# The value product of heads 2 and 3 moves behind all four score products (attention layer inside a two-layer kernel)

## The chip, the cores and the metric

The kernel runs on one core of a Trainium2 chip. The metric is the device time of one execution in microseconds. Engines are named as in the profile: PE (TensorE, the matmuls), PEld (its weight loads), DVE (VectorE), ACT (ScalarE), POOL (GpSimd), SP (SyncE, which here only issues transfers).

## The reference

Four residual blocks over an input of 4 batches x 256 rows x 512 columns, in float32. The change is in the third, the second attention layer: 32 query heads of 128, 8 key/value heads, so each key/value head ("group") serves four query heads.

```python
def _L1_attn_ref(x, Wq, Wk, Wv, Wo):          # NUM_HEADS 32, NUM_KV_HEADS 8, HEAD_DIM 128
    q = einsum('bth,oh->bto', x, Wq)          # split in heads; k and v the same with Wk, Wv
    q = q * cos + _rotate_half(q) * sin
    k = k * cos + _rotate_half(k) * sin
    scores = einsum('bkgtd,bksd->bkgts', qg, k) * scale
    scores = where(causal, scores, -inf)
    attn = softmax(scores, axis=-1)
    out = einsum('bkgts,bksd->bkgtd', attn, v)
    return einsum('bto,ho->bth', out, Wo)
x = x + layernorm(L0_attn(layernorm(x)))
x = x + layernorm(L0_ffn(layernorm(x)))
x = x + layernorm(_L1_attn_ref(layernorm(x)))   # the layer of this change
x = x + layernorm(_L1_ffn_ref(layernorm(x)))
```

## The kernel before

Every matmul is written as three (`split_product`, lines 177 to 179): each operand is held as a high and a low part, and high x high, low x high and high x low are summed in PSUM.

The attention layer works in 32 **units** u = 4g + b, one for each group g (0 to 7) and batch b (0 to 3). Groups 1 to 6 are one hardware loop, groups 0 and 7 are written out before and after it. Each engine runs its own function `step(g, b, ...)` once per unit, and the four functions are hand-ordered lists that meet only at semaphores. In a step, PE works on three units at once: it finishes unit u-1, does the attention of unit u, and projects keys, values and queries for unit u+1. Its order before the change, with the short names used below:

- S0 S1: the scores of heads 0 and 1 of unit u, into two score banks
- V1: the value product of heads 2 and 3 of unit u-1 (`prob_v(pe, u - 1, pb, 1)`), carried over from the unit before
- KV: key and value projection of unit u+1 (24 matmuls of 256 columns)
- S2 S3: the scores of heads 2 and 3, into the same two score banks, once DVE has masked S0 and S1
- Q0: first half of the query projection of u+1; T0 T1: transposes of the normalised probabilities of heads 0 and 1; Q1: second half; TV: transposes of v
- O0: output projection of unit u-1, first 128 rows; T2 T3; O1: its second 128 rows
- V0: the value product of heads 0 and 1 of unit u.

V0 and V1 write the same single PSUM bank, `BO`. It is emptied by a copy on ACT (`act_o`, line 1633, oT_hi<-bank) and then a subtraction on DVE (`dve_o`, line 1760, oT_lo<-bank,oT_hi), so `prob_v` waits for the emptying of the product before it:

```python
        if (p or past(u, 1)):
            pe.wait_ge(o_lo, u * 2 + p)
```

In the step of unit u these copies stand twice: `act_o`/`dve_o` for V0 at the very end, and those for V1 of unit u-1 near the start of the next step, on ACT between the exponentials of heads 0, 1 and `act_kv`, on DVE between the masks of heads 0, 1 and `dve_k_cos`.

Other lines that the prediction touches: `act_kv` copies v and the two halves of k out of PSUM (lines 1598, 1590, 1591) and starts, in this order, `dve_k_cos` (1705) with `pool_k` (1889), the second pair of masks (1744), the second pair of exponentials (1624), `act_k_hi` (1603), `act_q` (1590, 1591, q_rot<-bank) and `dve_q_cos` (1720), which PE awaits before O0 and O1 (`wait_q_left`), since O0 and O1 write the banks that the queries stood in. `dve_inverse` is the RECIPROCAL of line 1752; `pool_norm` (1901) scales the probabilities ahead of T0 to T3. `act_kvw` and `dve_kvw` (1574, 1699) split the next group's key/value weights in every unit with b = 2; `pool_wo` (1885) splits the output weights and lies in the first part of units with b = 1; `pool_qw` (1881) lies there in units with b = 3. Units 1, 30 and 31 also carry layer norms of neighbouring layers (`BATCH_NORM_STATS2`) on DVE. Unit 31 has nothing left to project.

Of the kernel before, what the change touches and what calls it, by code (L numbers as in the profile page):

```python
# [1316 lines left out]
def layer1_attention(nc, dram, keep, stream, XT, acc, ps, consts, tail, room):  # L1317
# [140 lines left out]
    def prob_v(pe, u, b, p):  # L1458
        n = b % 2
        pe.wait_ge(pT_lo, u * HG + 2 * p + 2)  # L1460
        if p == 0:
            pe.wait_ge(v_lo, u + 1)
        if (p or past(u, 1)):
            pe.wait_ge(o_lo, u * 2 + p)
        hs = slice(2 * p, 2 * p + 2)
        for kb, cols, qs in ((0, slice(0, 2 * P), slice(0, TB)), (1, slice(2 * P, SW), slice(P, TB))):
            last = split_product(pe, heads(BO)[:, :, qs], (v[n][0][:, kb, :], v[n][1][:, kb, :]),
                                 (pT[0][:, hs, cols], pT[1][:, hs, cols]), kb == 0, kb == 1)
        last.then_inc(pv_done, 1)
# [23 lines left out]
    def tensor(pe):  # L1493
        tail["pe_wo"](pe)
        for t in range(2 * BT):
            stream.turn(pe, 0, t, FIRST_BANKS[t])
        pe.wait_ge(stream.lo_out, BT)
        pe.wait_ge(kvw_lo, 1)
        project_kv(pe, 0, 0)
        tail["pe_x1T"](pe)  # L1500
        for t in range(2 * BT, NT - BT):
            stream.turn(pe, 0, t, FIRST_BANKS[t])
        pe.wait_ge(qw_lo, 2)
        pe.wait_ge(stream.lo_out, 2 * BT)
        project_q(pe, 0, 0, 0)
        project_q(pe, 0, 0, 1)
        tail["pe_ffn"](pe)
        turn_v(pe, 0, 0)
        pe.wait_ge(stream.lo_out, NT - BT)

        def step(g, b, before, after):
            u, nb, pb = g * NB + b, (b + 1) % NB, (b - 1) % NB
            scores(pe, u, b, 0)
            scores(pe, u, b, 1)
            if before:
                prob_v(pe, u - 1, pb, 1)
            if after:
                if nb == 0:
                    pe.wait_ge(kvw_lo, g + 2)
                if isinstance(g, int) and g == 0 and b == 2:  # L1520
                    pe.wait_ge(stream.lo_out, NT)
                project_kv(pe, u + 1, nb)
            scores(pe, u, b, 2)
            scores(pe, u, b, 3)
            if after:
                if nb == 0:
                    pe.wait_ge(qw_lo, g * 2 + 3)
                project_q(pe, u + 1, nb, 0)
            turn_prob(pe, u, b, 0)
            turn_prob(pe, u, b, 1)  # L1530
            if after:
                if nb == 0:
                    pe.wait_ge(qw_lo, g * 2 + 4)
                project_q(pe, u + 1, nb, 1)
                turn_v(pe, u + 1, nb)
            if before:
                wait_q_left(pe, u, after, 0)
                if pb == 0:
                    pe.wait_ge(wo_lo, g + 1)
                project_out(pe, u - 1, pb, 0)  # L1540
            turn_prob(pe, u, b, 2)
            turn_prob(pe, u, b, 3)
            if before:
                wait_q_left(pe, u, after, 1)
                project_out(pe, u - 1, pb, 1)
            done, rnd = finishing(g, b)
            if done is not None:
                stream.turn(pe, rnd, done * BT, BM[0])
            prob_v(pe, u, b, 0)
            if done is not None:  # L1550
                pe.wait_ge(stream.lo_out, rnd * NT + done * BT + 1)
                stream.turn(pe, rnd, done * BT + 1, BM[0])

        over_groups(pe, step)
        prob_v(pe, U - 1, NB - 1, 1)
        pe.wait_ge(added, U * 2 - 2)
        project_out(pe, U - 1, NB - 1, 0)
        project_out(pe, U - 1, NB - 1, 1)
# [72 lines left out]
    def act_o(act, u, b, p):  # L1631
        act.wait_ge(pv_done, u * 2 + p + 1)
        act.activation(oT[0][:, 2 * p:2 * p + 2, :], heads(BO), ACT.Copy).then_inc(o_hi, 1)  # L1633

    def scalar(act):
        tail["act_wo_out"](act)
        act_kvw(act, 0)
        for t in range(2 * BT):
            stream.hi(act, 0, t, FIRST_BANKS[t])
        act_qw(act, 0, 0)  # L1640
        act_qw(act, 0, 1)
        tail["act_x1T"](act)
        for t in range(2 * BT, NT - BT):
            stream.hi(act, 0, t, FIRST_BANKS[t])
        act_kv(act, 0, 0)
        act_k_hi(act, 0, 0)
        act_q(act, 0, 0, 0)
        act_q_hi(act, 0, 0, 0)
        act_q(act, 0, 0, 1)
        act_q_hi(act, 0, 0, 1)  # L1650
        tail["act_ffn_out"](act)
        act_v_hi(act, 0, 0)
        act.wait_ge(*tail["ffn_over"])
        act_wo(act, 0)

        def step(g, b, before, after):
            u, nb, pb = g * NB + b, (b + 1) % NB, (b - 1) % NB
            if b == 3 and more(g):
                act_qw(act, g + 1, 1)
            act_exp(act, u, b, 0)  # L1660
            act_exp(act, u, b, 1)
            if before:
                act_o(act, u - 1, pb, 1)
            if after:
                act_kv(act, u + 1, nb)
            act_exp(act, u, b, 2)
            act_exp(act, u, b, 3)
            if after:
                act_k_hi(act, u + 1, nb)
                if b == 2 and more(g):  # L1670
                    act_kvw(act, g + 1)
                act_q(act, u + 1, nb, 0)
            act_pT(act, u, b, 0)
            act_pT(act, u, b, 1)
            if after:
                act_q_hi(act, u + 1, nb, 0)
                act_q(act, u + 1, nb, 1)
                act_q_hi(act, u + 1, nb, 1)
                act_v_hi(act, u + 1, nb)
            act_pT(act, u, b, 2)  # L1680
            act_pT(act, u, b, 3)
            done, rnd = finishing(g, b)
            if done is not None:
                stream.hi(act, rnd, done * BT, BM[0])
            act_o(act, u, b, 0)
            if done is not None:
                stream.hi(act, rnd, done * BT + 1, BM[0])
            if b == 0 and past(g, 1):
                act_wo(act, g)
            if b == 2 and more(g):  # L1690
                act_qw(act, g + 1, 0)

        over_groups(act, step)
        act_o(act, U - 1, NB - 1, 1)

# [78 lines left out]
    def vector(dve):  # L1774
# [29 lines left out]
        def step(g, b, before, after):  # L1804
# [11 lines left out]
            if rnd == 1:  # L1816
                stream.post_apply(dve, 0, done)
                stream.add(dve, 0, done)
            if before:
                dve_o(dve, u - 1, pb, 1)  # L1820
            if after:
                dve_k_cos(dve, u + 1, nb)
            dve_inverse(dve, u, b, 0)
# [2 lines left out]
            if after:  # L1826
                dve_k_add(dve, u + 1, nb)
                dve_k_lo(dve, u + 1, nb)
            dve_inverse(dve, u, b, 1)
            if b == 2 and more(g):  # L1830
                dve_kvw(dve, g + 1)
            if done is not None:
# [421 lines left out]
```

## Time and profile before

| | |
|---|---|
| median of 3 runs | 1199.25 us (1197.17 to 1200.18) |
| the profiled execution | 1199.91 us, its span 1198.1 us |
| PE busy | 90% of the span (DVE 62%, ACT 51%, POOL 52%) |
| attention layer | from 301 us to about 993 us of the span |
| stretch of units 3 to 29 | 371 us to 937 us, some 20.8 to 21.4 us a unit |

The span runs from the first to the last instruction; the small rest of the execution's time lies around it. PE is the engine that is nearly always busy in the attention layer, so a unit's length is the sum of PE's matmuls and the gaps between them. Ends of matmuls are modelled in the trace, so gaps are read from starts.

### The profile page before, as it was taken

The numbers are of one execution on the slowest core, as the hardware profiler recorded it, in microseconds if no ns is written. First come the engines' busy times: TensorE is split into PE (matmuls) and PEld (weight loads), VectorE is DVE, ScalarE is ACT, GpSimd is POOL, SyncE is SP. The second block draws the span as 40 slices with busy tenths as digits, with TensorE's granted clock in tenths as the row PEclk, the third lists the DMA queues.
The fourth block names the chain that finished last, engine by engine and source line by source line (L and its number), as shares of the span: only waits on it lengthen the run. The fifth ranks groups of instructions, "written<-read, shape, count | busy, mean of one in ns | idle before, by whom it ended". The sixth has DMA issues, their size and how long they took to land.

```text
span 1198.1 us, 22841 instructions
## 1 busy us (share of the span) xinstructions
PE 1080.1 (90%) x7400; PEld 936.2 (78%) x7400; DVE 739.8 (62%) x2271; ACT 616.9 (51%) x1463; POOL 621.0 (52%) x720
## 2 busy tenths in 40 slices
PE   4678897786799999999999999999999978999995
PEld 3356675555689998989989999999989856888884
DVE  3778787757666666565566656565665775433446
ACT  3468776743556665656666565666666531111110
POOL 1589798854535344534544454453445424544444
PEclk9799999987899999999999999999999988999998
DMA  7111212021001011001101110010100100111101
GB/s 256 59 62 42 64 47 62 2 102 53 36 2 54 1 37 54 35 0 53 35 0 53 35 47 6 35 53 0 35 0 2 53 1 27 53 54 53 53 1 70
DMA packets 36920, 50.38 MB, mean 42 GB/s; under 512 B 4835, under 2 KB 26225, under 8 KB 35827
## 3 DMA queue, kind: packets, MB, share of 16 engines
q1 hardware_dynamic: 36240, 49.27, 12.2%
q8 instruction: 34, 0.56, 0.2%
q10 hardware_dynamic: 614, 0.29, 0.1%
q14 instruction: 32, 0.26, 0.1%
HBM read 44.10 MB, written 5.24 MB: 41 GB/s over the span
## 4 chain that ended last, share of the span: by engine, by line
PE 61%; DVE 8%; ACT 4%; issue 4%; POOL 1%; DVEq 0%; ACTq 0%; POOLq 0%
PE bank L177 20%; PE bank L178 19%; PE bank L179 19%; PE bank L1455 2%; ACT prob L1624 1%; DVE q_sum L1725 1%; DVE q_sum L1720 1%; ACT q_rot L1591 1%; ACT q_rot L1590 1%; DVE pT_lo L1756 1%; DVE turn_tok L1243 1%; DVE post_six L1225 1%; DVE XT_lo L1313 1%; DVE pre_six L1225 1%; DVE acc L1243 0%
## 5 line engine op out<-in xcount | busy, mean ns | idle before, releaser
L177 PE MATMUL bank<-XT_hi,w_hi 128*128 128x256 f32 x768 | 221.6, 288 | 3.8 <-DVE XT_lo L1313 3.8
L178 PE MATMUL bank<-XT_lo,w_hi 128*128 128x256 f32 x768 | 218.3, 284 | 0.0
L179 PE MATMUL bank<-XT_hi,w_lo 128*128 128x256 f32 x768 | 218.1, 284 | 0.0
L177 PEld LDWEIGHTS bank<-XT_hi,w_hi 128*128 128x128 f32 x768 | 147.1, 192 | 4.0 <-DVE XT_lo L1313 4.0
L1624 ACT ACTIVATE prob<-prob,neg_max 128x128 f32<-128x128 f32 (+1 forms) x256 | 113.3, 444 | 67.6 <-DVE neg_max L1744 67.6
L179 PEld LDWEIGHTS bank<-XT_hi,w_lo 128*128 128x128 f32 x768 | 146.7, 191 | 0.0
L178 PEld LDWEIGHTS bank<-XT_lo,w_hi 128*128 128x128 f32 x768 | 146.7, 191 | 0.0
L1901 POOL TENSOR_SCALAR prob<-prob,row_inv 128x128 f32<-128x128 f32 (+1 forms) x256 | 137.3, 554 | 4.9 <-DVE row_inv L1752 4.9
L1893 POOL TENSOR_TENSOR q_rot<-q_rot,sin 128x512 f32<-128x512 f32 x64 | 82.3, 1287 | 86.7 <-ACT q_rot L1591 86.7
L1889 POOL TENSOR_TENSOR k_rot<-k_rot,sin 128x256 f32<-128x256 f32 x32 | 23.6, 738 | 177.0 <-ACT k_rot L1591 177.0
L425 POOL TENSOR_TENSOR prob_lo<-prob,prob_hi 128x768 f16<-128x768 f32 x64 | 105.1, 1645 | 15.9 <-ACT prob_hi L576 15.9
L177 PE MATMUL bank<-wo_hi,oT_hi 128*128 128x512 f32 x256 | 107.4, 419 | 5.1 <-DVE q_sum L1720 3.1
L1613 ACT ACTIVATE q_hi<-q_sum 128x512 fp32r<-128x512 f32 x64 | 40.5, 633 | 120.2 <-DVE q_sum L1725 120.2
L179 PE MATMUL bank<-wo_hi,oT_lo 128*128 128x512 f32 x256 | 101.6, 397 | 0.0
L178 PE MATMUL bank<-wo_lo,oT_hi 128*128 128x512 f32 x256 | 101.2, 395 | 0.0
L736 DVE CUSTOM_DVE_ANT_0 scrap<-bank,causal 128x128 bf16<-128x128 f32 (+1 forms) x256 | 77.2, 350 | 20.8 <-PE bank L943 20.7
L1760 DVE TENSOR_TENSOR oT_lo<-bank,oT_hi 128x512 fp32r<-128x512 f32 x64 | 44.2, 690 | 70.3 <-ACT oT_hi L1633 70.3
L2066 DVE TENSOR_TENSOR h<-bank,act_gate 128x512 f32<-128x512 f32 x22 | 15.2, 691 | 106.0 <-PE bank L179 106.0
L2048 ACT ACTIVATE act_gate<-bank 128x512 f32<-128x512 f32 x22 | 13.1, 597 | 128.7 <-PE bank L179 128.7
L568 ACT ACTIVATE prob<-bank 128x512 f32<-128x512 f32 (+1 forms) x128 | 57.3, 486 | 41.3 <-PE bank L966 40.4
L1744 DVE CUSTOM_DVE_ANT_0 prob<-bank,causal 128x128 f32<-128x128 f32 (+1 forms) x256 | 75.9, 352 | 1.2 <-issue 0.5
L177 PE MATMUL bank<-k_hi,q_hi 128*128 128x128 f32 (+1 forms) x256 | 71.2, 278 | 1.7 <-DVE neg_max L1744 1.7
(195 smaller groups left out, 3219.0 us busy)
## 6 DMA issues: line engine op xcount, KB each, us to landing
wo_raw<-in_wo_dram SPq DMA_DIRECT2D x9, 1024.0 KB, 4.8
ffn_raw<-in_ffn_w_dram SPq DMA_DIRECT2D x11, 768.0 KB, 4.3
w_raw<-in_w_dram SPq DMA_DIRECT2D x8, 1024.0 KB, 6.2
q_aug<-q_bounce SPq DMA_DIRECT2D x112, 64.0 KB, 2.1
w_raw<-in_w_dram SPq DMA_DIRECT2D x8, 512.0 KB, 4.2
q_bounce<-q_stage SPq DMA_DIRECT2D x16, 192.0 KB, 2.0
X<-in_x_dram SPq DMA_DIRECT2D x4, 512.0 KB, 9.1
out_dram<-X SPq DMA_DIRECT2D x8, 256.0 KB, 2.0
```

The lines of the kernel that those rows point to most:

```text
L177: pe.matmul(out, lh, rh, start=first, stop=False)
L178: pe.matmul(out, lh, rl, start=False, stop=False)
L179: return pe.matmul(out, ll, rh, start=False, stop=last)
L425: pl.tensor_tensor(prob_lo[:, p % 4, :], prob[:, p % 3, :], prob_hi[:, p % 4, :], ALU.subtract).then_inc(lo_out, 1)
L568: act.activation(prob[:, p % 3, cols], ps[bank][:, 0:width], ACT.Exp, scale=SC0).then_inc(done, 1)
L736: dve.tensor_tensor_reduce(scrap[:, x, c0:c1], ps[x][:, c0:c1], causal[:, 2 * P - (c1 - c0):2 * P], -1.0, 3e38, ALU.add, ALU.min, neg_max[ ...
L1613: act.activation(q[b % 2][0][:, 2 * p:2 * p + 2, :], q_sum[:, :, :], ACT.Copy).then_inc(q_hi, 1)
L1624: act.activation(prob[:, h, c0:c1], prob[:, h, c0:c1], ACT.Exp, bias=neg_max[:, h, qb:qb + 1], scale=-1.0, accum_out=row_sum[:, h, qb:qb + ...
L1744: dve.tensor_tensor_reduce(prob[:, h, c0:c1], ps[BS[h % 2]][:, c0:c1], causal[:, 2 * P - (c1 - c0):2 * P], -SC1, 3e38, ALU.add, ALU.min, n ...
L1760: dve.tensor_tensor(oT[1][:, 2 * p:2 * p + 2, :], heads(BO), oT[0][:, 2 * p:2 * p + 2, :].bitcast(F32), ALU.subtract).then_inc(o_lo, 1)
L1893: pl.tensor_tensor(q_rot[:, :, :], q_rot[:, :, :], over_pair(sin), ALU.mult).then_inc(q_sin, 1)
L1901: pl.tensor_scalar(prob[:, h, c0:c1], prob[:, h, c0:c1], row_inv[:, h, qb:qb + 1], 1.0, ALU.mult, ALU.mult)\
```

## The change

In all steps three lines move and nothing is added or taken away: on PE, V1 of the unit before goes from behind S1 to behind S3, on ACT its copy goes from behind the first pair of exponentials to behind the second pair, and on DVE its subtraction goes from ahead of `dve_k_cos` to behind the second `dve_inverse`.

```diff
@@ tensor
             scores(pe, u, b, 0)
             scores(pe, u, b, 1)
-            if before:
-                prob_v(pe, u - 1, pb, 1)
             if after:
...
                 project_kv(pe, u + 1, nb)
             scores(pe, u, b, 2)
             scores(pe, u, b, 3)
+            if before:
+                prob_v(pe, u - 1, pb, 1)
@@ scalar
             act_exp(act, u, b, 1)
-            if before:
-                act_o(act, u - 1, pb, 1)
             if after:
                 act_kv(act, u + 1, nb)
             act_exp(act, u, b, 2)
             act_exp(act, u, b, 3)
+            if before:
+                act_o(act, u - 1, pb, 1)
@@ vector
-            if before:
-                dve_o(dve, u - 1, pb, 1)
             if after:
                 dve_k_cos(dve, u + 1, nb)
             dve_inverse(dve, u, b, 0)
...
             dve_inverse(dve, u, b, 1)
+            if before:
+                dve_o(dve, u - 1, pb, 1)
```

On PE, at the end of S3 in unit 1 (k and q are the score operands, pT and v those of the value product, XT and w those of the projection), the change puts these six matmuls, and takes the same six away from behind S1:

```order
 L178 MATMUL bank<-k_1_lo,q_1_hi 128x256
 L179 MATMUL bank<-k_1_hi,q_1_lo 128x256
+L177 MATMUL bank<-pT_hi,v_0_hi 128x512
+L178 MATMUL bank<-pT_lo,v_0_hi 128x512
+L179 MATMUL bank<-pT_hi,v_0_lo 128x512
+L177 MATMUL bank<-pT_hi,v_0_hi 128x2x128
+L178 MATMUL bank<-pT_lo,v_0_hi 128x2x128
+L179 MATMUL bank<-pT_hi,v_0_lo 128x2x128
 L177 MATMUL bank<-XT_hi,w_hi 128x256
 L178 MATMUL bank<-XT_lo,w_hi 128x256
```

So KV now follows S1 directly, and V1 stands between S3 and Q0.

On ACT, the same unit in the changed kernel, from the copies of k to those of q:

```order
L1598 ACTIVATE vT<-bank 128x256
L1590 ACTIVATE k_rot<-bank 64x256
L1591 ACTIVATE k_rot<-bank 64x256
L1624 ACTIVATE prob,row_sum<-prob,neg_max 128x128
L1624 ACTIVATE prob,row_sum<-prob,neg_max 128x256
L1624 ACTIVATE prob,row_sum<-prob,neg_max 128x128
L1624 ACTIVATE prob,row_sum<-prob,neg_max 128x256
L1633 ACTIVATE oT_hi<-bank 128x512
L1603 ACTIVATE k_0_hi<-k_sum 128x256
L1590 ACTIVATE q_rot<-bank 64x512
```

Line 1633 stood ahead of line 1598 before, and now stands between the exponentials and the copies of k and q.

On DVE, the end of the same stretch in a unit with b = 2, where the split of the next weights (line 1699) follows:

```order
 L1714 TENSOR_TENSOR k_1_lo<-k_sum,k_1_hi 128x256
 L1752 RECIPROCAL row_inv<-row_sum 128x4
+L1760 TENSOR_TENSOR oT_lo<-bank,oT_hi 128x512
 L1699 TENSOR_TENSOR w_lo<-w_raw,w_hi 128x4x256
 L1720 TENSOR_TENSOR q_sum<-bank,cos 128x512
```

Line 1760 came from ahead of line 1705, and now stands ahead of line 1720, for which O0 waits. The queues of POOL and SP are as before.

## Rows read from the trace of the kernel before

**Rows 1.** The page, busy time and share of the span
```profile
PE 1080.1 (90%) x7400; PEld 936.2 (78%) x7400; DVE 739.8 (62%) x2271; ACT 616.9 (51%) x1463; POOL 621.0 (52%) x720
```

**Rows 2.** Waits of PEld, 372 to 940 us: total, times, longest
```profile
PEld bank L177 <- issue: 6.7, 22, 0.3
PEld bank L177 <- DVE q_sum L1720: 3.4, 6, 0.6
PEld bank L177 <- DVE oT_lo L1760: 1.5, 6, 0.2
```

**Rows 3.** Timeline of PE in unit 28: start us, duration us, instruction
```profile
896.07 0.28 PE L178 MATMUL bank<-k_lo,q_hi 128*128 128x256 f32 x1
896.19 0.28 PE L179 MATMUL bank<-k_hi,q_lo 128*128 128x256 f32 x1
896.60 0.47 PE L177 MATMUL bank<-pT_hi,v_hi 128*128 128x512 f32 x1
896.91 0.40 PE L178 MATMUL bank<-pT_lo,v_hi 128*128 128x512 f32 x1
...
897.73 0.28 PE L177 MATMUL bank<-XT_hi,w_hi 128*128 128x256 f32 x1
...
911.86 0.47 PE L177 MATMUL bank<-wo_hi,oT_hi 128*128 128x512 f32 x1
```

**Rows 4.** Timeline of DVE in unit 28; in brackets the idle time before
```profile
895.76 0.69 DVE L1760 TENSOR_TENSOR oT_lo<-bank,oT_hi 128x512 fp32r<-128x512 f32 x1 [0.54 <-ACT oT_hi L1633]
...
902.34 0.17 DVE L1752 RECIPROCAL row_inv<-row_sum 128x4 f32<-128x4 f32 x1
...
906.52 0.69 DVE L1720 TENSOR_TENSOR q_sum<-bank,cos 128x512 f32<-128x512 f32 x1 [0.73 <-ACT q_rot L1591]
...
910.68 0.69 DVE L1720 TENSOR_TENSOR q_sum<-bank,cos 128x512 f32<-128x512 f32 x1 [0.54 <-ACT q_rot L1591]
```

**Rows 5.** Timeline of ACT in unit 28
```profile
898.81 0.58 ACT L1633 ACTIVATE oT_hi<-bank 128x512 fp32r<-128x512 f32 x1
900.78 0.38 ACT L1598 ACTIVATE vT<-bank 128x256 f32<-128x256 f32 x1 [1.39 <-PE bank L179]
...
904.85 0.40 ACT L1603 ACTIVATE k_hi<-k_sum 128x256 fp32r<-128x256 f32 x1
905.27 0.60 ACT L1590 ACTIVATE q_rot<-bank 64x512 f32<-64x512 f32 x1
```

**Rows 6.** Timelines of POOL and PE, units 28 and 29 (b = 0, 1)
```profile
902.04 0.74 POOL L1889 TENSOR_TENSOR k_rot<-k_rot,sin 128x256 f32<-128x256 f32 x1 [10.80 <-ACT k_rot L1591]
...
918.43 4.60 POOL L1885 TENSOR_TENSOR wo_lo<-wo_raw,wo_hi 128x2048 fp32r<-128x2048 f32 x1 [6.42 <-ACT wo_hi L1587]
...
923.69 1.81 POOL L1901 TENSOR_SCALAR prob<-prob,row_inv 128x128 f32<-128x128 f32 x4
...
925.62 0.82 PE L1455 MATMUL bank<-ident_sb,prob 128*128 128x128 f32 x6
```

**Rows 7.** Timelines of DVE and PE in unit 26 (b = 2)
```profile
864.05 1.23 DVE L1699 TENSOR_TENSOR w_lo<-w_raw,w_hi 128x1024 fp32r<-128x1024 f32 x1 [0.44 <-ACT w_hi L1574]
...
870.20 0.50 PE L177 MATMUL bank<-wo_hi,oT_hi 128*128 128x512 f32 x1 [0.32 <-DVE q_sum L1720]
```

**Rows 8.** Timelines of DVE and PE in unit 1
```profile
317.01 4.99 DVE L1725 TENSOR_TENSOR q_sum<-q_sum,q_rot 128x512 f32<-128x512 f32 x1 [0.68 <-POOL q_rot L1893]
...
323.30 0.42 DVE L1734 TENSOR_TENSOR v_lo<-bank,v_hi 128x256 fp32r<-128x256 f32 x1
...
325.39 0.77 PE L177 MATMUL bank<-pT_hi,v_hi 128*128 128x512 f32 x1 [7.00 <-DVE oT_lo L1760]
```

**Rows 9.** Timeline of DVE in unit 30
```profile
949.62 0.68 DVE L1720 TENSOR_TENSOR q_sum<-bank,cos 128x512 f32<-128x512 f32 x1
```

**Rows 10.** Timelines of ACT and PE in unit 31
```profile
970.43 0.49 ACT L1624 ACTIVATE prob<-prob,neg_max 128x256 f32<-128x256 f32 x1
...
970.99 0.78 PE L177 MATMUL bank<-wo_hi,oT_hi 128*128 128x512 f32 x1
```

## The prediction

> **What bounds the kernel now.** Start with the page: PE is busy for 90% of the span and no other engine above 62% [rows 1], so I look for gaps on PE, in the attention layer, where all edits are. The list of PE's waits shows almost nothing in the steady part, which would end the case; but the list of its weight loads for 372 to 940 us shows 28 short waits, 6.7 + 1.5 = 8.2 us in all, 22 called "issue" and 6 "DVE oT_lo", beside six of 3.4 us in all for DVE q_sum [rows 2]. Twenty-eight is one for each of units 3 to 30. The next view is the timeline of one of them. In unit 28 the last score matmul starts at 896.19, 0.12 behind the one before it (the row at 896.07), so the next could start at 896.31; V1 starts at 896.60: a gap of 0.29 [rows 3]. What ends it is read on DVE: the subtraction that empties the bank behind V0 runs from 895.76 to 896.45, and V1 starts 0.15 after that [rows 3, 4]. In unit 1, where the same wait lasts 7.00 us [rows 8], PE also starts 0.15 after that subtraction has ended. So V0, the copy on ACT and the subtraction on DVE take longer than S0 and S1, and PE waits for its single output bank in every unit. After the gap the first matmul takes 0.47 instead of 0.40 [rows 3]: 0.07 more.
>
> **The change part by part.** The six matmuls of V1 are the same ones, so no work goes or comes; only what waits on what.
>
> *The wait for the bank.* In the changed order KV and S2, S3 stand between V0 and V1, over 4 us more. The subtraction has long ended, so the 0.29 and the 0.07 go: about 0.37 a unit. Six units at the head of a loop pass have a somewhat smaller gap (the difference between 28 x 0.31 and the 8.2 of [rows 2]); I count 0.31 for these. For units 3 to 29: 21 x 0.37 + 6 x 0.31 = 9.6 us.
>
> *Does another wait take its place?* S2 needs the mask of head 0. ACT's o copy at 898.81 stands behind both first exponentials and so behind both masks [rows 5]; S2 would start at 896.31 + 24 x 0.12 (KV) = 899.2. No wait. O0 needs V1's copies: in the new order they end near 906, and O0, whose 12 matmuls and six transposes lie ahead of the row at 911.86, starts at 908.5. No wait.
>
> *The chain to q_cos.* This is where the moved copies can hurt. From KV's end run k's copies, masks, exponentials, k_hi, the q copies and q_cos, which O1 waits for. V1 no longer stands ahead of KV, so KV ends earlier against the start of the unit: by V1's own 1.13 (896.60 to 897.73) and the gap of 0.29, 1.42 in all [rows 3]. ACT sits idle 1.39 ahead of k's copies, PE being the one it awaits [rows 5], and loses the o copy there, so all of it passes on. Then the o copy (0.58) stands ahead of k_hi: net 0.84 earlier. The q copies begin 0.64 earlier, as Q0's end is next to bind (it moves by only 0.37, and lies about 0.3 ahead of the row at 905.27). On DVE the o subtraction occupies the 0.73 that DVE idled ahead of q_cos [rows 4, 5]; in sequence it costs 0.61 and fits. So q_cos of both halves come 0.64 earlier while PE comes 0.37 earlier. O1's slack was 911.86 minus 911.37 (910.68 + 0.69), 0.49 [rows 3, 4], and grows. No loss. If that cover were gone, O1 would wait for up to 0.8 a unit (a rival, below).
>
> *Units with b = 2.* There DVE also splits weights for 1.23, and O1 waits for q_cos: 0.32 by PE's row, 3.4 us / 6 = 0.57 by the weight loads, which see all of it [rows 2, 7]. Here the subtraction does lengthen the chain: the split could start 0.84 earlier, but DVE, idle 0.44 ahead of it [rows 7], is now busy for 0.61, so it starts 0.67 earlier (0.84 - 0.61 + 0.44). PE comes to O1 0.37 earlier, so 0.30 of the 0.57 goes beside it. Units 6 to 26: 6 x 0.30 = 1.8 us. Bounds: nothing, and the whole 0.57 (3.4 us). In unit 2 the bank wait is absent, so only q_cos's gain counts: 0.3 us.
>
> *Units with b = 1.* POOL's long split runs from 918.43 to 923.03, then come k's product and the scaling, which ends at 925.50; the transposes begin at 925.62 and the second one, 0.28 later, needs that end [rows 6]. This chain hangs on V0, not on KV, so it does not move while PE comes 0.37 earlier: I take 0.07 lost in each of 7 units, 0.5 us; at most the whole 0.37 (2.6 us).
>
> A rule bears on these units. The DVE reciprocal ahead of the second masks, and these masks, come to lie under POOL's 4.60 us split. In the trace a RECIPROCAL at 902.34 took its usual 0.17 inside a POOL TENSOR_TENSOR (902.04 to 902.78) [rows 4, 6], and the masks read PSUM: no wait, as summed. The Trainium skill, SBUF — State Buffer, section "Who interferes with whom", says that DVE and GpSimd share a pair of ports as an exclusive lock, taken by a DVE instruction with two SBUF inputs or in a 2-port mode; the 4.99 us of an addition of two SBUF tensors, seven times its usual 0.69, agrees [rows 8]. By this rule the reciprocal, with one SBUF input, would be held only if it ran in a 2-port mode.
>
> *Unit 1.* PE waits 7.00 us until 325.39 for the subtraction; the addition of 4.99 holds up all of DVE [rows 8]. In the new order PE waits for v_lo instead, which KV needs: it ends at 323.72 [rows 8], so KV starts at about 323.9. KV and S2, S3 then run while DVE works off its queue. KV's end moves by about 2.6, but k_cos by only 2.0 (DVE is busy until then), less 0.53 for the o copy and 0.61 for the subtraction: 0.9 is left at q_cos, which O0 then waits for. Gain 0.9 us; bounds 0 and the 1.5 by which PE alone would move.
>
> *Unit 30.* A layer norm (2.1 us on DVE) sits between the second reciprocal and q_cos, and O0 already waits for q_cos (949.62 + 0.68) [rows 9]: zero slack, on a chain with the subtraction newly in it. The chain's head cannot use KV's lead, since ACT is busy with exponentials until 942.1: it gains the o copy's 0.5, pays it back later, and pays 0.61 on DVE. Loss 0.65 us.
>
> *Unit 31.* No projections cover anything. The last exponential ends at about 970.9, O0 starts at 970.99 [rows 10]. With the subtraction gone from ahead of it the first reciprocal and the exponentials end 0.6 earlier, 970.3; then the o copy (0.6) and the subtraction (0.7) and 0.15: O0 at 971.75. Loss 0.75 us. V1 itself only moves from one idle gap of PE to another.
>
> *Sum.* -9.6 - 1.8 - 0.3 + 0.5 - 0.9 + 0.65 + 0.75 = **-10.7 us**. The profiled execution, 1199.91 with a span of 1198.1, would become 1189.2 with a span of 1187.4; it lies 0.66 above the median shown, so for the median: 1199.25 - 10.7 = **1188.5 us**, ratio 0.991.
>
> **The rivals.**
> - *The wait comes back elsewhere, no change (1199).* PE would lose the 0.37 again at S2, O0 or O1. For it: O1 waits in b = 2 units now, and q_cos is the next thing to bind. Against: the slack of 0.49 and masks 1.6 us early. Chance 0.06.
> - *Slower, by the copies in the q chain.* Place: ACT between the exponentials and k_hi, DVE ahead of q_cos, 0.58 + 0.61 = 1.19. It decides where the chain's head moves by less than 1.19 - 0.49 = 0.7; I have 1.42. If the head did not move at all, O1 would come 0.7 later in 27 units: +19 us, 1218. For it: in units 30 and 31 just this happens. Against: ACT's 1.39 idle [rows 5]. Chance 0.03.
> - *The port lock holds the reciprocal in b = 1 units.* It would wait from about 1.2 us earlier until 923.03; q_cos turns from 0.64 earlier to about 0.4 later and O1 takes back PE's 0.37 in 7 units: 2.6 us less gain, 1191. For it speaks only that these two have not been seen side by side for so long. By the Trainium skill, in the section named above, it would need the 2-port case. Chance 0.05.
> - *A partial gain*: the O1 waits of b = 2 stay whole, unit 1 gives nothing and the ends cost double: 10.7 - 1.8 - 1.2 - 1.4 = 6.3, 1193. Chance 0.06.
>
> **How the numbers follow.** The forecast as summed has 0.80. A change of this kernel is told from none at about 0.3%, 3.6 us. Faster by more than that takes in the forecast, the port rival and the partial gain: 0.91; same 0.06; slower 0.03. Range: upwards the b = 1 bound, the partial gain and half of the spread of the runs: 1193.5. Downwards the O1 waits vanish (another 1.6) and the ends cost nothing (1.4): 1185.5.
>
> **What the profile after would show.** V1 behind S3 and KV 0.12 after S1's last matmul, with no 0.29 gap; the 28 short weight-load waits gone; a plain unit at about 20.45 us instead of 20.82; k_hi following an o copy without idle; O1 in b = 2 units waiting about 0.27 instead of 0.57; unit 1's long wait shorter by 1.5 but PE waiting near 1 us ahead of O0; O0 of units 30 and 31 later against their starts. I am wrong if plain units stay at 20.8 us, and too low if O0 or O1 of plain units get an idle time ahead of them.

## The result: faster by 1.2%, and more than forecast

The changed kernel takes 1185.88 us (median of 4 runs, 1180.49 to 1190.48) against 1198.94 us for the kernel before (4 runs, 1197.17 to 1200.18): a ratio of 0.9882 [0.9844, 0.9919]. On the 1199.25 us of the prediction that is 1185.1 us, 14.2 less, where 10.7 less were forecast, and a little under the low end of the range, 1185.5. The profiled execution took 1190.48 us with a span of 1188.7 us; it is the longest of the four, which matters below. Two of the 11 runs of the kernel before that stand beside after_third and o_behind_split were slow (1369.69 and 1533.32 us, at a granted clock of 0.74 and 0.65) and are left out of those two ratios.

On the page of the profile after, PE is busy 4.6 us less than in [rows 1], although it executes the same 7400 matmuls; the other half of the 9.4 us by which the two spans differ is idle time of PE. How the 4.6 us divide isn't shown: the first matmul behind each gap became shorter by 0.07 us, and the other layers have their own spread, told below.

```profile
PE 1075.5 (90%) x7400; PEld 934.9 (79%) x7400; DVE 737.5 (62%) x2271; ACT 617.4 (52%) x1463; POOL 623.3 (52%) x720
```

The waits of the weight loads in the same stretch of units, 372 to 928 us (total, times, longest), answer to [rows 2]. All three lines of that group, 11.6 us together, are gone, and there is one new one, of 1.3 us, for the scaling on POOL:

```profile
PEld bank L1455 <- POOL prob L1901: 1.3, 7, 0.4
```

The timeline of PE in unit 28 (it starts at 883.59) answers to [rows 3]. The first matmul of KV stands 0.12 behind the last one of S1, and the first of V1 0.12 behind the last of S3, at 0.40 us instead of 0.47:

```profile
884.85 0.28 PE L179 MATMUL bank<-k_hi,q_lo 128*128 128x256 f32 x1
884.97 0.28 PE L177 MATMUL bank<-XT_hi,w_hi 128*128 128x256 f32 x1
...
889.08 0.28 PE L179 MATMUL bank<-k_hi,q_lo 128*128 128x256 f32 x1
889.20 0.40 PE L177 MATMUL bank<-pT_hi,v_hi 128*128 128x512 f32 x1
```

Where the time came from is counted from start to start of the units (the first matmul of S0), a column for each b, and from the last unit's start to the first matmul of the layer behind. "After" is the trace of this result; the second and third column are other executions of the same kernel, from the experiments below. "Forecast" is the prediction's terms put in the same rows.

| difference to before, us | forecast | after | after_again | after_third |
|---|---|---|---|---|
| 14 units with b = 0 or 3 (3 to 28) | -4.8 | -4.32 | -4.33 | -4.33 |
| 7 units with b = 1 (5 to 29) | -2.1 | -1.33 | -2.05 | -2.09 |
| 6 units with b = 2 (6 to 26) | -4.0 | -5.61 | -5.56 | -5.57 |
| unit 1 | -0.9 | -1.40 | -1.35 | -1.40 |
| unit 2 | -0.3 | -0.22 | -0.25 | -0.23 |
| unit 30 | +0.65 | +0.14 | +0.16 | +0.13 |
| unit 31 to the next layer | +0.75 | +1.68 | -0.76 | -0.79 |
| sum | -10.7 | -11.06 | -14.10 | -14.28 |

The second trace of the kernel before differs from the first by 0.1 us in this sum. Two of the three traces after give the 14 us of the medians. The trace of the result gives only 11.06, and its layer also begins 1.2 us later (302.37 us for 301.14), in code that the change doesn't touch. Such spread ahead of the layer is found in all kernels here: this start lies between 295.8 and 302.7 us, and in the stretch from 60 to 120 us, for one, the granted clock was 1.00 in the trace before, 0.94 in this one and 0.91 in after_again.

### The profile page after: what moved, and what is told of

Same layout as the page of the kernel before. It is cut to its first block, busy times and chain, and to the rows that moved or that the text cites. A ratio compares the mean times of both kernels' runs of the same rounds, so it can differ in the third digit from the quotient of the medians.

```text
span 1188.7 us, 22841 instructions
## 1 busy us (share of the span) xinstructions
PE 1075.5 (90%) x7400; PEld 934.9 (79%) x7400; DVE 737.5 (62%) x2271; ACT 617.4 (52%) x1463; POOL 623.3 (52%) x720
## 4 chain that ended last, share of the span: by engine, by line
PE 66%; DVE 7%; ACT 2%; issue 2%; POOL 2%; DVEq 0%; ACTq 0%; POOLq 0%
PE bank L177 21%; PE bank L178 21%; PE bank L179 21%; PE bank L1455 3%; DVE turn_tok L1243 1%; DVE q_sum L1725 1%; DVE post_six L1225 1%; ACT prob L1624 1%; DVE XT_lo L1313 1%; POOL prob L1901 1%; PE bank L1434 1%; DVE pre_six L1225 1%; DVE acc L1243 0%; POOL q_rot L1893 0%; DVE ln_six L133 0%
## 5 line engine op out<-in xcount | busy, mean ns | idle before, releaser
L177 PE MATMUL bank<-XT_hi,ffn_w_hi 128*128 128x512 f32 x176 | 70.4, 400 | 1.9 <-DVE XT_lo L1313 1.9
```

Of the source, the lines that this page charges most:

```text
L177: pe.matmul(out, lh, rh, start=first, stop=False)
```

## Experiments

All ratios are to the kernel before on the same chip. Diffs are against the changed kernel.

### after_again, before_again and after_third: the two kernels unaltered

> The changed kernel once more, unaltered. Its profiled execution gained 11.1 us inside the second attention layer (from the first scores of unit 0 to the first gate/up matmul), close to the 10.7 forecast, but the median of its four runs lay 13 to 14 us below the kernel before, and these runs spread over 10 us (1180.5 to 1190.5) where those of before spread over 3. Theory A: the change gives about 11 us and the rest is the run-to-run spread of the first layer and its clock, which the change does not touch: then over more runs the ratio comes nearer 0.991 (0.989 to 0.992), this trace has again 680.0 to 681.0 us in the second attention layer, and the stretches ahead of it and behind it differ from the first trace by microseconds. Theory B: the changed kernel has a further real gain of 3 us: the ratio stays at 0.988 and the layer itself is at 677 to 678 us.

> The kernel before once more, unaltered, against itself: what two sets of runs of one kernel differ by, and a second trace of it. Theory A (the change gives 11 to 14 us inside the layer, the rest of the spread comes from stretches that it does not touch): units 3 to 29 take 565.3 us again to within 0.5, while the stretch from unit 31 to the first gate/up matmul (31.73 us in the first trace) and the first 301 us differ by 1 to 4 us. Theory B (the kernel before is steady and only the changed one varies): both within 0.3 us of the first trace. Ratio 0.998 to 1.002.

> The changed kernel a third time. Two traces of it have 554.1 and 553.4 us in units 3 to 29 (before: 565.3 twice) and 33.41 and 30.97 us from unit 31 to the first gate/up matmul (before: 31.73 twice). Theory: the change takes 11.3 to 11.9 us in units 3 to 29 in every execution, and the last stretch takes one of two lengths by whether the half clock falls on O0. So 553.3 to 554.2 us, and either 30.8 to 31.1 or 33.2 to 33.6; ratio to before 0.9875 to 0.990. Rival: the last stretch varies freely, then it is somewhere else.

| | median us (runs) | kernel before, median us (runs) | ratio | span us |
|---|---|---|---|---|
| after_again | 1184.03 (6) | 1195.71 (12) | 0.9886 [0.9856, 0.9916] | 1184.3 |
| after_third | 1183.27 (6) | 1198.19 (11) | 0.9881 [0.9854, 0.9907] | 1181.3 |
| before_again | 1198.91 (12) | 1199.41 (17) | 1.0004 [0.9990, 1.0019] | 1196.7 |

The ratio of the changed kernel comes out at 0.988 or 0.989 each time. In after_again and after_third the attention layer takes 677.5 and 677.3 us, which was theory B of after_again: the further 3 us lie inside this layer and aren't spread of the others. The kernel before takes 565.3 us in units 3 to 29 in both its traces, as expected. The traces are the last columns of the table above: everything repeats to 0.1 us but two rows, the units with b = 1 and the last unit.

### v1_behind_kv: V1 behind KV, ahead of S2

```diff
                 project_kv(pe, u + 1, nb)
+            if before:
+                prob_v(pe, u - 1, pb, 1)
             scores(pe, u, b, 2)
             scores(pe, u, b, 3)
-            if before:
-                prob_v(pe, u - 1, pb, 1)
```

`act_o` goes behind `act_kv` and `dve_o` behind `dve_inverse` 0 in the same way.

> V1 stands behind KV and ahead of S2, its ACT copy behind the copies of k and v, its DVE subtraction behind the first reciprocal. Bank theory: all that V1 needs is more time behind V0 than S0 and S1 give, 0.29 us more; KV gives 2.85. Then plain units are as long as in the changed kernel, 20.46 to 20.50 us, with no gap ahead of V1. The o copy on ACT now lies in idle time ahead of the second exponentials, so units 30 and 31 lose nothing against the kernel before: the layer at 678.5 to 679.5 us, 1 to 2 us better than the changed kernel, ratio about 0.990. Rival: what helps is that V1 lies behind S3, by the lead that it gives to the masks of heads 2 and 3; then plain units come out between 20.5 and 20.8 and the O1 wait in units with b = 2 is back at 0.3 or more.

Measured: 1186.05 us, 0.9913 [0.9884, 0.9942]. Units with b = 0 or 3 take 20.46 us, as in the changed kernel (20.47 to 20.49): for the bank it is enough that KV stands between V0 and V1. Units with b = 2 take 20.78, not 20.49, and these six waits are all that the weight loads have between 372 and 928 us:

```profile
PEld bank L177 <- DVE q_sum L1720: 1.7, 6, 0.3
```

So with the copies in this place the wait for q_cos is halved, and in the place of the change it is gone. That the change took the whole of it isn't owed to the bank. The timeline of DVE in unit 26 (S0 at 844.29) shows what is lost here: the subtraction now stands ahead of the masks of heads 2 and 3, and the first of these starts 6.88 us behind S0.

```profile
850.28 0.17 DVE L1752 RECIPROCAL row_inv<-row_sum 128x4 f32<-128x4 f32 x1
850.56 0.69 DVE L1760 TENSOR_TENSOR oT_lo<-bank,oT_hi 128x512 fp32r<-128x512 f32 x1
851.17 0.28 DVE L1744 CUSTOM_DVE_ANT_0 prob<-bank,causal 128x128 f32<-128x128 f32 x1
```

In the changed kernel the same mask follows the reciprocal directly, 6.10 behind S0 (unit 26, S0 at 842.63):

```profile
848.62 0.17 DVE L1752 RECIPROCAL row_inv<-row_sum 128x4 f32<-128x4 f32 x1
848.73 0.29 DVE L1744 CUSTOM_DVE_ANT_0 prob<-bank,causal 128x128 f32<-128x128 f32 x1
```

Of these 0.78 us the o copy gives back 0.48 on ACT, where it no longer stands ahead of k_hi, and the second q_cos starts 0.29 later (16.11 behind S0 for 15.82): just the 0.29 by which the unit is longer. The wait of the recorded rival came, but not for its reason: V1 ahead of S2 is not what holds the masks, as S2 has ended at 6.14. The other expectation missed in part. Unit 30 lost 0.36 us against the kernel before, more than in the changed kernel (0.14), and the layer, 677.9 us, is no better than the changed kernel's 677.5 and 677.3. Its last unit, 29.25 us, is the shortest of all; it comes back under unit 31.

### pe_only and copies_only: each half of the change alone

pe_only keeps the new order on PE and puts the copies back:

```diff
             act_exp(act, u, b, 1)
+            if before:
+                act_o(act, u - 1, pb, 1)
             if after:
                 act_kv(act, u + 1, nb)
...
+            if before:
+                dve_o(dve, u - 1, pb, 1)
             if after:
                 dve_k_cos(dve, u + 1, nb)
```

> Only PE's part of the change: V1 behind S3, both copies at their old places, ahead of the copies of k and v. ACT then stands at the o copy until V1 has ended, 6.7 us into the unit instead of 2.8, and with it the copies of k, the second masks and exponentials, and q_cos. Chain theory: k's copies start at about 7.4 us instead of 5.9 (before) or 4.5 (changed), T0 and T1 wait about 1.2 us for the normalised probabilities, and a plain unit takes 21.6 to 22.0 us; 27 units: 1220 to 1232 us, ratio 1.018 to 1.028. Rival (the place of the copies is of no account, PE alone sets the pace): plain units at 20.5, ratio 0.991.

copies_only keeps the new places of the copies and puts `prob_v` back behind S1.

> Only the ACT and DVE parts of the change: V1 at its old place behind S1, with the wait for the bank, its copies behind the second exponentials and behind the second reciprocal. This prices the moved copies alone. The gap ahead of V1 stays at 0.29. k_hi comes 0.48 later (one o copy) and q_cos about 0.5 later, against a slack of 0.49 at O1 less the time from its end to O1: plain units 20.82 to 20.95 us. In units with b = 2 the whole 0.6 comes through: 22.0 us instead of 21.4. Sum 4 to 8 us slower than before, ratio 1.003 to 1.007. If the copies are free wherever they stand: ratio 1.000.

pe_only: 1234.09 us, 1.0308 [1.0271, 1.0346], more than the 1.018 to 1.028 expected; units with b = 1 or 3 take 21.98 us instead of 20.82, as expected, but those with b = 0 take 22.12 and those with b = 2 22.95 instead of 21.42. The timeline of ACT in its unit 28 (S0 at 928.18) shows the copy for V1 ahead of those of k, and so behind the end of S3:

```profile
935.05 0.60 ACT L1633 ACTIVATE oT_hi<-bank 128x512 fp32r<-128x512 f32 x1 [2.88 <-PE bank L179]
935.54 0.38 ACT L1598 ACTIVATE vT<-bank 128x256 f32<-128x256 f32 x1
```

ACT, which in the changed kernel copies v 4.42 us behind S0 (888.01 - 883.59), does it 7.36 behind it here. The chain from there reaches POOL's product for k at 936.81, and the scaling behind it now makes PE wait twice in one unit, at T0 and T1:

```profile
938.41 0.55 PE L1455 MATMUL bank<-ident_sb,prob 128*128 128x128 f32 x3 [0.55 <-POOL prob L1901]
...
939.44 0.55 PE L1455 MATMUL bank<-ident_sb,prob 128*128 128x128 f32 x3 [0.49 <-POOL prob L1901]
```

This is the slower rival's kind of loss, a late head of the chain, at a place that the rival hadn't named: T0 and T1 and not O1.

copies_only: 1209.27 us, 1.0092 [1.0057, 1.0126], more than the 1.003 to 1.007 expected. Its waits of weight loads, 372 to 928 us, show the wait for the bank as it was, and the wait for q_cos at O0 or O1 more than doubled against the 3.4 us of [rows 2]:

```profile
PEld bank L177 <- DVE q_sum L1720: 7.4, 18, 0.6
PEld bank L177 <- issue: 6.4, 21, 0.3
PEld bank L177 <- DVE oT_lo L1760: 1.5, 6, 0.2
```

Units with b = 0 lose 0.35 us on average, with b = 2 0.47, the others 0.12; units 3 to 29 together 6.9. In unit 26 the second q_cos starts 17.24 us behind S0 (859.48) here, and 16.75 behind it (852.70) in the kernel before:

```profile
876.72 0.69 DVE L1720 TENSOR_TENSOR q_sum<-bank,cos 128x512 f32<-128x512 f32 x1 [0.54 <-ACT q_rot L1591]
```
```profile
869.45 0.69 DVE L1720 TENSOR_TENSOR q_sum<-bank,cos 128x512 f32<-128x512 f32 x1 [0.54 <-ACT q_rot L1591]
```

So the two copies in the q chain together cost 0.49 us and not the 1.19 of their durations. ACT's copy costs 0.48 (k_hi starts 10.45 behind S0 for 9.97), and the subtraction fits into DVE's idle time. This run is the case that the slower rival priced, the head of the chain not moving at all: 0.7 us in each of 27 units, 19 us. It lost 6.9. The gain needs both halves, and is no sum of them (+3.1% and +0.9% make -1.2%).

### last_unit_old: unit 31 alone in the old order

```diff
             scores(pe, u, b, 1)
+            if before and not after:
+                prob_v(pe, u - 1, pb, 1)
...
-            if before:
+            if before and after:
                 prob_v(pe, u - 1, pb, 1)
```

and the same for the copies, with the subtraction behind `dve_inverse` 0.

> The changed kernel, but in unit 31, which has no projections, V1 stands behind S1 again, with the o copy ahead of the second exponentials and the subtraction behind the first reciprocal. Theory: the change loses there because O0 follows the second exponentials, the o copy and the subtraction (PE waited 1.36 and 0.38 us for it in the two traces). Then O0 has no idle time for that subtraction, and the stretch from unit 31 to the first gate/up matmul takes 29.0 to 30.0 us as in v1_behind_kv, 1 to 4 us less than in the two traces of the changed kernel; units 1 to 29 as in those; the layer at 675.5 to 677 us, ratio to before 0.986 to 0.989. Rival (that stretch is set by the granted clock alone): it comes out anywhere between 31.0 and 33.5 as in the changed kernel.

Measured: 1184.48 us, 0.9884 [0.9861, 0.9908], span 1178.9 us: the same as the changed kernel within the intervals. The stretch from unit 31 to the next layer was expected at 29.0 to 30.0 us and took 30.78. In its trace O0 of unit 31 starts 9.37 us behind S0, against 9.97 before and 10.74 or 10.75 in two traces after. The layer's end comes 30.78 us behind S0, against 30.97 and 30.94. So 1.37 us won at O0 leave under 0.2 at the end; what takes them is told under unit 31 below.

### wo_early and both: the output weights' split ahead of unit 0

```diff
         pl.memset(acc[:, :, :], 0.0).then_inc(acc_zero, 1)
+        pool_wo(pl, 0)
...
-            if b == 0:
+            if b == 0 and past(g, 1):
                 pool_wo(pl, g)
```

"both" has this and last_unit_old.

> The changed kernel, but POOL splits the output weights of group 0 ahead of unit 0's work instead of behind it. Theory: the one long wait of the layer, in unit 1 (7.00 us before, 5.38 us in the changed kernel, for v_lo), is DVE's addition of two SBUF tensors standing still for 4.3 us beside POOL's 4.5 us split. With the split elsewhere the addition takes 0.69 us, KV of unit 1 waits about 1 us instead of 5.4, and TensorE keeps its full clock there: units 0 and 1 together 42 to 43 us instead of 47.6 (unit 0 loses 0.5 to 1 us, since its first scaling starts later). Ratio to before 0.984 to 0.987. Rival (DVE's queue with the layer norms is what holds unit 1): the addition is short but units 0 and 1 still take over 46 us.

> The two together, last_unit_old and wo_early. They touch different stretches, so the gains add: the layer at 671 to 673 us, 19 to 21 us below the kernel before, ratio 0.981 to 0.984. If the early split only moves the hold-up to the layer norms of units 1 and 2, no more than last_unit_old: 0.986 to 0.989.

Measured: wo_early 1180.49 us, 0.9850 [0.9831, 0.9868]; both 1180.26 us, 0.9845 [0.9827, 0.9863]. These are the fastest kernels of the study, and not told apart from each other: the ratio of "both" lies outside the 0.981 to 0.984 expected, so last_unit_old added nothing measurable on top of wo_early, as it had added nothing alone. Unit 1 falls from 31.90 us to 27.77. In the changed kernel POOL's split and DVE's addition start within 0.1 us of each other and end within 0.6:

```profile
318.24 4.99 DVE L1725 TENSOR_TENSOR q_sum<-q_sum,q_rot 128x512 f32<-128x512 f32 x1 [0.68 <-POOL q_rot L1893]
...
318.16 4.52 POOL L1885 TENSOR_TENSOR wo_lo<-wo_raw,wo_hi 128x2048 fp32r<-128x2048 f32 x1
...
325.00 0.58 PE L177 MATMUL bank<-XT_hi,w_hi 128*128 128x256 f32 x1 [5.38 <-DVE v_lo L1734]
```

In wo_early the split runs long ahead of it, the same addition takes 0.69, and the wait of PE goes from 5.38 to 1.26. Units 0 and 1 together take 43.6 us, where 42 to 43 were expected, for 47.6 in the changed kernel:

```profile
313.54 0.69 DVE L1725 TENSOR_TENSOR q_sum<-q_sum,q_rot 128x512 f32<-128x512 f32 x1 [0.69 <-POOL q_rot L1893]
...
300.18 4.62 POOL L1885 TENSOR_TENSOR wo_lo<-wo_raw,wo_hi 128x2048 fp32r<-128x2048 f32 x1 [1.83 <-ACT wo_hi L1587]
...
316.01 0.39 PE L177 MATMUL bank<-XT_hi,w_hi 128*128 128x256 f32 x1 [1.26 <-DVE v_lo L1734]
```

### o_behind_split: in units with b = 2 the subtraction behind the weights' split

```diff
             dve_inverse(dve, u, b, 1)
-            if before:
-                dve_o(dve, u - 1, pb, 1)
             if b == 2 and more(g):
                 dve_kvw(dve, g + 1)
+            if before:
+                dve_o(dve, u - 1, pb, 1)
```

> The changed kernel, but in the seven units with b = 2 and a further group, DVE's subtraction of V1 stands behind the split of the next key/value weights instead of ahead of it. The amount of work is the same; the subtraction no longer lies in DVE's idle time ahead of the split, and so lengthens the chain to q_cos. Theory: in the changed kernel the O1 wait of these units vanished since that idle time took the subtraction; here the split starts about 0.3 us earlier, the subtraction adds 0.6, q_cos comes 0.2 to 0.4 us later than in the changed kernel and O1 waits again: these units at 20.7 to 21.0 us instead of 20.48, the seven together 1.5 to 4 us more, all others unchanged. Rival (O1 has slack of its own there): 20.48 again.

Measured: 1189.24 us, 0.9932 [0.9906, 0.9959]. Units with b = 2 take 20.95 us instead of 20.49, unit 2 0.39 more than in the changed kernel, and the others are within their spread. DVE in unit 26 (S0 at 843.24) has the idle 0.43 ahead of the split again, as in [rows 7], and O1 waits again:

```profile
853.65 1.23 DVE L1699 TENSOR_TENSOR w_lo<-w_raw,w_hi 128x1024 fp32r<-128x1024 f32 x1 [0.43 <-ACT w_hi L1574]
854.79 0.68 DVE L1760 TENSOR_TENSOR oT_lo<-bank,oT_hi 128x512 fp32r<-128x512 f32 x1
855.39 0.68 DVE L1720 TENSOR_TENSOR q_sum<-bank,cos 128x512 f32<-128x512 f32 x1
...
860.28 0.50 PE L177 MATMUL bank<-wo_hi,oT_hi 128*128 128x512 f32 x1 [0.20 <-DVE q_sum L1720]
```

So the place ahead of the split is worth 0.46 us in each of these units, because the subtraction there fills DVE's idle time. The prediction had counted on that with 0.44.

## Why the prediction was right in its direction and too small in its size

**The wait for the bank** went as reasoned. Units with b = 3 take 20.47 us for a forecast 20.45. A gain of 0.345 a unit (20.82 to 20.475) was counted as 0.37, and the units at the head of a loop pass gave 0.27 for 0.31: in 14 units 0.5 us too much. In units 3 to 29 no wait came at S2, O0 or O1, so the rival of no change fell, and so did the slower one. v1_behind_kv bears the mechanism out: with KV alone between V0 and V1 these units are as short.

**The port rival fell**: the reciprocal of a unit with b = 1 runs at 910.07, inside POOL's split, in 0.17 us, and all 64 of the layer take 0.16 to 0.18.

```profile
910.07 0.17 DVE L1752 RECIPROCAL row_inv<-row_sum 128x4 f32<-128x4 f32 x1
...
906.76 4.62 POOL L1885 TENSOR_TENSOR wo_lo<-wo_raw,wo_hi 128x2048 fp32r<-128x2048 f32 x1 [6.70 <-ACT wo_hi L1587]
```

**Units with b = 1: the sum came out by luck, the step did not.** They were to lose 0.07 of their gain at T0 and T1, that is to win 0.30 each, 2.1 us in seven. after_again and after_third show a mean of 0.29 and 0.30, but not one unit wins 0.30 in after_third: six of them win the whole 0.34, and unit 29 wins 0.02. The prediction let POOL's chain stand still. Its start does (k's product starts 7.25 us behind S0, for 7.23 before), but its length changes. Because KV ends earlier, the masks ahead of DVE's addition for k are done earlier, and the addition starts at 8.02, where it was 8.63: it now meets the first of POOL's four scalings. In unit 25 of the first trace (S0 at 822.04) the addition takes 0.43 us and the four scalings 1.90:

```profile
830.06 0.43 DVE L1710 TENSOR_TENSOR k_sum<-k_sum,k_rot 128x256 f32<-128x256 f32 x1 [0.73 <-POOL k_rot L1889]
...
830.01 1.90 POOL L1901 TENSOR_SCALAR prob<-prob,row_inv 128x128 f32<-128x128 f32 x4
```

In unit 25 of after_third (S0 at 817.40) it is the addition that takes longer, 0.59, and the scalings take 1.79:

```profile
825.42 0.59 DVE L1710 TENSOR_TENSOR k_sum<-k_sum,k_rot 128x256 f32<-128x256 f32 x1 [0.72 <-POOL k_rot L1889]
...
825.37 1.79 POOL L1901 TENSOR_SCALAR prob<-prob,row_inv 128x128 f32<-128x128 f32 x4
```

All 21 units with b = 1 of the three traces sort by this. Where the first scaling takes 0.37 to 0.39 us, the scalings end at about 9.76 behind S0 and the unit takes 20.46 to 20.49. Where it takes 0.64, they end at about 9.86 and the unit takes 20.57 to 20.63. Where in unit 29 the fourth one too takes 0.71 beside the subtraction for k_lo, they end at 10.1 and the unit takes 20.80 to 20.84. The seven waits of 1.3 us in all shown above are of the second and third kind. after_again has three units of the second kind, so it varies within one execution. What decides which of the two instructions takes longer isn't settled.

**Failed: "0.30 of the 0.57 goes beside it" in units with b = 2.** All of it went, 1.6 us more in six units. The step that failed is the one before it, that the split starts 0.67 earlier. Unit 26 after (S0 at 842.63) on ACT and DVE, against [rows 7] (S0 at 852.70):

```profile
851.18 0.58 ACT L1633 ACTIVATE oT_hi<-bank 128x512 fp32r<-128x512 f32 x1
851.66 0.41 ACT L1603 ACTIVATE k_hi<-k_sum 128x256 fp32r<-128x256 f32 x1
...
852.53 0.66 DVE L1760 TENSOR_TENSOR oT_lo<-bank,oT_hi 128x512 fp32r<-128x512 f32 x1
853.11 1.22 DVE L1699 TENSOR_TENSOR w_lo<-w_raw,w_hi 128x1024 fp32r<-128x1024 f32 x1
854.28 0.69 DVE L1720 TENSOR_TENSOR q_sum<-bank,cos 128x512 f32<-128x512 f32 x1
...
859.23 0.48 PE L177 MATMUL bank<-wo_hi,oT_hi 128*128 128x512 f32 x1
```

From start to start the o copy costs ACT 0.48 us, not the 0.58 of its row: 0.10. The subtraction costs DVE 0.58, not 0.61, and from k_lo to the split it lengthens the way by only 0.06 (852.10 to 853.11, where it was 0.95 before), not by 0.61 - 0.44 = 0.17: another 0.11. So the split starts 10.48 behind S0 for 11.35 before, which is 0.87 earlier; and as it costs 1.17 from start to start, where it was 1.23, q_cos starts 0.93 earlier (11.65 for 12.58). PE comes to O1 earlier by its own 0.35, and with the whole wait of 0.57 gone by 0.92. So the chain just suffices: O1 starts 0.09 behind the end of q_cos (858.45 + 0.69). Three small errors, 0.10, 0.11 and 0.06, made 1.8 us of what came out as 3.4. The prediction had the 3.4 as its bound.

**Failed: units 1 and 30, the loss on DVE's chain.** Unit 30 lost 0.14 where 0.65 was forecast, unit 1 won 1.40 where 0.9 was; 0.5 us in each, from one cause. In both, a layer norm ends in a small TENSOR_SCALAR ahead of q_cos. Before, in unit 30, it lay inside a product of POOL and took 0.66 us, until that product ended (948.39 + 1.29 = 949.68):

```profile
949.04 0.66 DVE L1230 TENSOR_SCALAR pre_var_eps<-pre_mv 128x2 f32<-128x2 f32 x1
...
948.39 1.29 POOL L1893 TENSOR_TENSOR q_rot<-q_rot,sin 128x512 f32<-128x512 f32 x1 [1.94 <-ACT q_rot L1591]
```

After, the subtraction pushes it to the end of that product (936.74 + 1.30 = 938.04), and it takes 0.17:

```profile
935.88 0.66 DVE L1760 TENSOR_TENSOR oT_lo<-bank,oT_hi 128x512 fp32r<-128x512 f32 x1
...
937.99 0.17 DVE L1230 TENSOR_SCALAR pre_var_eps<-pre_mv 128x2 f32<-128x2 f32 x1
938.07 0.69 DVE L1720 TENSOR_TENSOR q_sum<-bank,cos 128x512 f32<-128x512 f32 x1
...
936.74 1.30 POOL L1893 TENSOR_TENSOR q_rot<-q_rot,sin 128x512 f32<-128x512 f32 x1 [2.42 <-ACT q_rot L1591]
```

In unit 1 it is 0.67 before and 0.17 after. Most of the subtraction's 0.58 was thus paid by a stall that was there already; the prediction read its "2.1 us on DVE" for the layer norm without asking what 0.66 of it was. The Trainium skill, SBUF — State Buffer, section "Who interferes with whom", says that `tensor_scalar` can enter a 2-port mode, in which it and a GpSimd instruction block each other for a whole instruction. The trace agrees, with 0.66 us inside POOL's product and 0.17 at its end; in which mode the instruction ran, no row shows. By the same section of the Trainium skill a DVE instruction with two SBUF inputs contends with a GpSimd instruction that reads SBUF. The traces agree: the addition takes 4.99 us beside the split in the changed kernel, and 0.69 away from it in wo_early.

**Unit 31: the term was right, and the row it stands in was not.** O0 starts 0.77 us later against its S0 (10.74 for 970.99 - 961.02 = 9.97), for a forecast 0.75. But the time to the layer's end moved by +1.68 in one trace and by -0.76 and -0.79 in two others. In this unit PE idles much, and the granted clock is down to 0.50 for some stretches. The windows of the kernel before, from its S0 (start and end; length and busy time of PE, PEld, DVE, ACT and POOL, each with its count; granted clock, DMA share, GB/s) show it at 0.50 from 969.02 to 973.02, where T0, T1 and the first of O0 are:

```profile
969.02:973.02 4.00, 3.39 (x11) 2.70 (x12) 2.49 (x12) 2.71 (x10) 2.89 (x8) 0.50 0.02 4
973.02:977.02 4.00, 4.00 (x18) 3.22 (x17) 2.01 (x5) 0.66 (x2) 3.81 (x4) 0.71 0.00 0
```

In after_again it is 0.50 from 951.92 to 955.92, 4 us behind S0, under S2, S3 and V1. That costs nothing, since O0 waits for the subtraction in any case (10.75 behind S0, for 10.74 in the trace of the result), and O0 itself, from 958.67 to 961.50, is at a granted clock of 1.00:

```profile
951.92:955.92 4.00, 3.66 (x15) 3.49 (x16) 4.00 (x19) 2.35 (x11) 0.87 (x3) 0.50 0.01 2
955.92:959.92 4.00, 3.62 (x17) 3.02 (x16) 2.33 (x8) 2.83 (x10) 2.38 (x6) 0.73 0.01 4
959.92:971.92 12.00, 8.77 (x47) 7.04 (x46) 10.32 (x20) 4.56 (x7) 4.83 (x4) 0.99 0.00 0
```

In the trace of the result it is 0.50 from 961.51 to 965.51, all of it within O0:

```profile
961.51:965.51 4.00, 4.00 (x10) 2.93 (x10) 1.10 (x4) 0.00 (x0) 3.62 (x3) 0.50 0.00 0
```

Between O0 and the T2 behind it lie 4.85 us before, 2.83 in after_again and 5.26 in this trace. So the same matmuls cost 2 us more or less, by where the lower clock falls. The order of the work decides what stands under it; that it also decides where it falls is not shown, as one kernel has it in two places. It accounts for last_unit_old too: there the clock is 0.50 from 950.80 to 954.80, O0 takes 4.61, and the lead of 1.37 us is gone.

That it is the clock and not the order is borne out by v1_behind_kv and "both", which run unit 31 in the same order as last_unit_old, with O0 9.36 and 9.37 behind S0. The stretch takes 29.25 us in the one and 31.31 in the other, for 30.78: O0 takes 4.00 and 4.96. In v1_behind_kv the last 24 matmuls of the layer also run at a granted clock of 1.00 and take 5.57 us; in after_again they have a mean of 0.76 and take 7.17.

**The account.** From -10.7: b = 2 another -1.6, units 1 and 30 -1.0, the clock in unit 31 -1.5, and +0.5 for the bank's wait: -14.3, for -14.10 and -14.28 in two traces. In unit 31 the forecast step, O0 later by 0.75, was right, and what the prediction put at nothing was the clock. Whether the new order brings these -1.5 isn't shown: of five traces with this order in unit 31 (the three above, wo_early and o_behind_split) four have 30.89 to 30.97 us there and one 33.40. The low end of the range allowed for the first of these and for units 30 and 31 costing nothing; that unit 1 gains 0.5 more and unit 31 ends earlier than before was outside it. The high end took in half of the spread of the runs and the low end none; and the three parts that the high end names add up to more than the 5.0 us by which it lies above the forecast.

The order "V0 ahead of O1", which would free the bank for V1 still earlier, wasn't tried.

## What to carry to other kernels

Move a value product, or any consumer of a single bank, behind work that fills the time of the bank's emptying, and move the emptying copies with it: here one without the other was slower by 3.1% and 0.9%. Price work that joins a chain by the distance from one start to the next in a row without idle time, and not by its duration; and look at each short instruction of that chain for one that lasts several times its usual time beside GpSimd, since there the stall, not the work, is what will move. A chain whose start stays where it was can still change its length, by what a neighbour engine now runs beside it. Where a tail stage runs partly at the lower clock, take several traces before a difference of 2 us is put down to the order.

## What the runs showed of the hardware

- A copy of 128x512 from PSUM on ACT has a row of 0.58 us and lets the next instruction start after 0.48; a subtraction of that shape on DVE 0.66 and 0.58.
- A TENSOR_SCALAR of 128x2 elements took 0.66 us inside a GpSimd TENSOR_TENSOR and 0.17 at its end; a RECIPROCAL of 128x4 took 0.17 inside one of 4.62 us.
- A DVE addition of two SBUF tensors of 128x256 started within 0.06 us of a GpSimd TENSOR_SCALAR of 128x128: in some units they took 0.43 and 0.64 us, in others 0.59 and 0.37.
- Two executions of one kernel had the granted clock of 0.50 at different places of the same unit, and its length differed by 2.4 us (33.41 and 30.97).
